# One order table for twelve attention heads in place of two repeated head patterns

## The chip, the cores and the metric

The kernel runs on one core of a Trainium2 chip. The metric is the device time of one launch in microseconds (us). Before the change it is 2595.48 us, the median of three runs (2594.13 to 2596.64).

## What is computed

The kernel is one layer of a small transformer over 8 batches: a tokenizer (Fourier features of 512 points, times a matrix), a text part of 32 rows appended, layer norm, attention with 12 heads, layer norm, and a soft mixture of four experts. The change touches the order of work in attention alone:

```python
def _L0_attn_ref(x, w_qkv, w_o):
    qkv = jnp.einsum('bpv,havn->bhapn', x, w_qkv)          # 8 x 544 x 192, 12 heads of 64
    q, k, v = (qkv[:, :, 0], qkv[:, :, 1], qkv[:, :, 2])
    scores = jnp.einsum('bhqn,bhkn->bhqk', q, k) / scale
    attn = jax.nn.softmax(scores, axis=-1)
    out = jnp.einsum('bhqk,bhkn->bhqn', attn, v)
    return jnp.einsum('bpi,ij->bpj', out.transpose(...), w_o)
h = h + _L0_attn_ref(_layernorm(h, axis=-1), L0_attn_w_qkv, L0_attn_w_o)
```

## The kernel before

The kernel has three phases one after the other: `tok_phase`, `attn_phase`, `ffn_phase`. Each loops over the 8 batches in hardware (`Fori`), so the body of a batch is the same eight times. A batch has 544 rows, cut into five tiles of 128, 128, 128, 128 and 32. Between the phases stands a barrier.

Inside a batch of attention, the work is cut into steps, and each engine gets a list of these steps, in a fixed order. The engines are coupled by semaphores only. A step is named by a letter, a head and a number:

- **Qp.0, Qp.1** (`QK`): queries, then keys, of a pair of heads p. TensorE: ten matmuls into a slot. ScalarE copies the slot rounded to `at_qk_h` (L657), VectorE writes the rest, `at_q_l` or `at_k_l` (L741). SyncE then copies both by ten DMAs into the stacked operands `at_q_s`, `at_k_s`, `at_k_z` (L587, L592, L596), four for Qp.0 and six for Qp.1. ScalarE's next copy into `at_qk_h` waits until the stacking of the pair before has landed (`stacked`).
- **Vt**: values of row tile t, ten matmuls (L821); ScalarE copies them rounded, VectorE writes the rest (L649, L734). The last tile takes four instructions on each of the two, the others two.
- **Sn.i**: scores of head n, row tile i, four matmuls into a slot (L846, L847). VectorE takes the negated row maximum (L748), ScalarE then the exponential into `at_prob` (L663), which frees the slot.
- **Tn.i**: transposes of `at_prob` into a bank (L863 for i = 0, else L868). ScalarE copies to `at_pt_h` (L670), VectorE writes `at_pt_l` (L755), which frees the bank. Tn.0 waits for all exponentials of head n.
- **Pn.t**: product of V with the transposed probabilities, accumulated in `at_o` (L880, L883). Pn.t waits until T up to n.(t+1) is done. After Pn.4 ScalarE copies `at_o` to `at_o_s` (L674).
- **Yn**: output projection of head n (L897), the first four row tiles into a slot, the fifth into a bank. VectorE adds two tiles to `h` (L769), ScalarE scales three (L690), GpSimd adds those (L628).
- **LSt, LMt, LAt** (VectorE): layer norm of the next batch; GpSimd makes `ln_rstd` between LM4 and LA0. **R0, R1** (`TR`) transpose its rows for the next batch, and Q0.0 and Q0.1 at the end of a batch are already those of the next one.

There are two slots and two banks, taken in turn in TensorE's order: a step that needs a slot waits until the slot user before the last is done with it, by `wait_slot_free`, and likewise `wait_bank_free` for the banks. So TensorE's list also decides who waits for whom. The last step of a batch is Y11, and after it the loop turns round.

The order before comes from two patterns, one for even and one for odd heads (`ATTN_STAGES`), which `attn_order` repeats with the head number as offset; `extra_steps` fills the places named E.

Of the kernel before, what the change touches and what calls it, by code (L numbers as in the profile page):

```python
# [24 lines left out]
P = 128  # L25
# [14 lines left out]
NH, HD = 12, 64  # L40
NP = NH // 2
# [359 lines left out]
def take_wait(eng, taken):  # L401
# [8 lines left out]

ATTN_STAGES = {
# [6 lines left out]
}  # L420


def attn_order(engine):


    steps = []
    for n in range(NH + 2):
        for token in ATTN_STAGES[engine][n % 2].split():
            name, i = token[0], int(token[1:] or 0)
            head = n - {"T": 1, "P": 1, "p": 2, "Y": 2}.get(name, 0)  # L430
            if name == "E":
                steps += extra_steps(n, i)
            elif name == "Q":
                if n // 2 + 1 < NP:
                    steps.append(("QK", n // 2 + 1, n % 2))
            elif 0 <= head < NH:
                steps.append(("Y", head) if name == "Y" else ("PV" if name in "pP" else name, head, i))
    return steps


def extra_steps(n, i):

    if n == 0:
        return [("V", i)]
    if n in (6, 7, 8):
        return [(("LS", "LM", "LA")[n - 6], i)]
    if n == 10 and i in (2, 3):
        return [("TR", i - 2)]  # L450
    if n == 11 and i in (2, 3):
        return [("QK", 0, i - 2)]
    return []


def attn_phase(nc, sem, h, lead, wo_d):

    steps, act_steps, dve_steps = (attn_order(engine) for engine in ("tensor", "scalar", "vector"))
    slot_of = {s: i for i, s in enumerate(x for x in steps if x[0] in ("TR", "QK", "S", "Y"))}
    bank_of = {s: i for i, s in enumerate(x for x in steps if x[0] in ("T", "Y"))}  # L460
# [992 lines left out]
```

## Time and profile before

| | |
|---|---|
| median of the runs | 2595.48 us |
| time of the profiled execution | 2593.96 us |
| span in its profile | 2592.2 us |
| TensorE matmul busy | 2411.2 us, 93% of the span |
| VectorE, ScalarE, GpSimd busy | 70%, 58%, 10% |
| mean granted TensorE clock | 0.987 |

The span is the time from the first to the last instruction in the profile; 1.8 us of the execution lie outside it. A busy share is an average over the phases; it does not say which engine another one waits for.

### The profile page before, as it was taken

The numbers are of one execution on the slowest core, as the hardware profiler recorded it, in microseconds if no ns is written. First come the engines' busy times: TensorE is split into PE (matmuls) and PEld (weight loads), VectorE is DVE, ScalarE is ACT, GpSimd is POOL, SyncE is SP. The second block draws the span as 40 slices with busy tenths as digits, with TensorE's granted clock in tenths as the row PEclk, the third lists the DMA queues.
The fourth block names the chain that finished last, engine by engine and source line by source line (L and its number), as shares of the span: only waits on it lengthen the run. The fifth ranks groups of instructions, "written<-read, shape, count | busy, mean of one in ns | idle before, by whom it ended". The sixth has DMA issues, their size and how long they took to land. (4 is left out here: it accounts for less than half of the span.)

```text
span 2592.2 us, 50050 instructions
## 1 busy us (share of the span) xinstructions
PE 2411.2 (93%) x16168; PEld 2231.4 (86%) x16168; DVE 1803.4 (70%) x3339; ACT 1491.3 (58%) x3165; POOL 248.2 (10%) x368
## 2 busy tenths in 40 slices
PE   8999999998989899898998989989789999999999
PEld 8999999997878788888887888888667987898788
DVE  8988888876867778686786867868565345535543
ACT  4444444436767677676776767767554345435442
POOL 0000000010111201011111111111110001001100
PEclk9999999999999999999999999999899999999999
DMA  3000000102212122221212212222300000000000
GB/s 140 21 20 16 20 20 16 31 23 62 66 45 66 45 55 55 48 63 45 66 45 61 59 45 57 53 58 66 130 1 7 6 0 6 6 6 0 6 6 6
DMA packets 52335, 100.48 MB, mean 39 GB/s; under 512 B 9264, under 2 KB 13872, under 8 KB 50864
## 3 DMA queue, kind: packets, MB, share of 16 engines
q1 hardware_dynamic: 52144, 98.11, 14.8%
q8 instruction: 98, 1.61, 0.3%
q14 instruction: 93, 0.76, 0.1%
HBM read 26.49 MB, written 3.34 MB: 12 GB/s over the span
## 5 line engine op out<-in xcount | busy, mean ns | idle before, releaser
L321 PE MATMUL tok_acc<-tok_w,tok_feat 128*128 128x192 f32 x3456 | 565.4, 327 | 10.0 <-ACT tok_feat L258 10.0
L321 PEld LDWEIGHTS tok_acc<-tok_w,tok_feat 128*128 128x128 f32 x3456 | 563.7, 191 | 11.3 <-issue 10.3
L663 ACT ACTIVATE at_prob<-at_slot,at_negmax 128x544 f32<-128x544 f32 (+1 forms) x480 | 340.5, 709 | 150.3 <-DVE at_negmax L748 146.4
L748 DVE TENSOR_REDUCE at_negmax<-at_slot 128x1 f32<-128x544 f32 (+1 forms) x480 | 342.6, 714 | 104.7 <-PE at_slot L847 98.1
L670 ACT ACTIVATE at_pt_h<-at_bank 128x512 fp32r<-128x512 f32 (+3 forms) x672 | 317.0, 487 | 91.7 <-PE at_bank L868 77.4
L868 PE MATMUL at_bank<-ident,at_prob 128*128 128x128 f32 (+1 forms) x1920 | 292.8, 275 | 45.2 <-DVE at_pt_h L755 24.4
L755 DVE TENSOR_TENSOR at_pt_l<-at_bank,at_pt_h 128x512 fp32r<-128x512 f32 (+1 forms) x480 | 290.2, 605 | 51.7 <-ACT at_pt_h L670 44.4
L846 PE MATMUL at_slot<-at_k_s,at_q_s 128*128 128x272 f32 (+1 forms) x960 | 291.9, 323 | 25.2 <-issue 15.5
L868 PEld LDWEIGHTS at_bank<-ident,at_prob 128*128 128x128 f32 (+1 forms) x1920 | 208.1, 132 | 89.7 <-issue 80.7
L628 POOL TENSOR_TENSOR h<-at_scaled,h 128x192 f32 (+1 forms) x288 | 162.8, 593 | 1096.7 <-ACT at_scaled L690 1096.7
L847 PE MATMUL at_slot<-at_k_z,at_q_s 128*128 128x272 f32 (+1 forms) x960 | 260.6, 290 | 0.0
L880 PE MATMUL at_o<-at_pt_h,at_v_s 128*128 128x272 f32 x960 | 253.0, 301 | 0.0
L258 ACT ACTIVATE tok_feat<-tok_turn 128x1024 f32<-128x1024 f32 x96 | 101.5, 1058 | 229.0 <-PE tok_acc L321 204.7
L846 PEld LDWEIGHTS at_slot<-at_k_s,at_q_s 128*128 128x128 f32 (+1 forms) x960 | 168.2, 175 | 44.6 <-issue 17.5
L220 DVE SCALAR_TENSOR_TENSOR tok_turn<-tok_x,tok_freq,tok_whole 128x512 f32<-128x512 f32 x240 | 174.6, 769 | 42.6 <-ACT tok_feat L261 21.0
L883 PE MATMUL at_o<-at_pt_l,at_v_s 128*128 128x272 f32 x768 | 202.2, 288 | 0.0
L880 PEld LDWEIGHTS at_o<-at_pt_h,at_v_s 128*128 128x128 f32 x960 | 174.7, 188 | 2.9 <-DVE at_pt_h L755 1.7
L847 PEld LDWEIGHTS at_slot<-at_k_z,at_q_s 128*128 128x128 f32 (+1 forms) x960 | 168.8, 176 | 4.3
L897 PE MATMUL at_slot<-at_wo,at_o_s 128*128 128x192 f32 x768 | 142.9, 329 | 11.1 <-ACT at_o_s L674 6.4
L883 PEld LDWEIGHTS at_o<-at_pt_l,at_v_s 128*128 128x128 f32 x768 | 145.0, 189 | 0.0
L1265 DVE TENSOR_TENSOR ff_y<-ff_slot,ff_b 128x192 f32<-128x192 f32 x64 | 19.9, 352 | 172.4 <-PE ff_slot L1375 172.4
L1168 ACT ACTIVATE ff_hid<-ff_slot,ff_b 128x256 f32<-128x256 f32 x192 | 73.5, 481 | 111.0 <-PE ff_slot L1294 111.0
(179 smaller groups left out, 4628.6 us busy)
## 6 DMA issues: line engine op xcount, KB each, us to landing
at_k_s<-at_qk_h SPq DMA_DIRECT2D x196, 136.0 KB, 2.4
at_q_s<-at_qk_h SPq DMA_DIRECT2D x98, 136.0 KB, 2.4
at_q_s<-at_q_l SPq DMA_DIRECT2D x98, 136.0 KB, 2.4
at_k_z<-at_k_l SPq DMA_DIRECT2D x98, 136.0 KB, 2.4
tok_x<-in_x_dram SPq DMA_DIRECT2D x40, 256.0 KB, 2.6
tok_w<-in_w_tok_dram SPq DMA_DIRECT2D x4, 1152.0 KB, 9.6
out_dram<-h SPq DMA_DIRECT2D x8, 384.0 KB, 2.7
at_stage<-in_w_qkv_dram SPq DMA_DIRECT2D x2, 1152.0 KB, 11.0
```

Of the source, the lines that this page charges most:

```text
L220: dve.scalar_tensor_tensor(turn[:, s, jj, :], x[:, c, :], freq[:, j:j + 1], whole[:, jj, :], ALU.mult, ALU.subtract).then_inc(turn_ok.sem, 1)
L321: last = pe.matmul(acc[t][:, 0:D], feat[:, s, kind, jj, t * P:(t + 1) * P], w[:, k, :], start=(k == 0), stop=(k == NKU - 1))
L628: pool.tensor_tensor(row, scaled[0:TQ[t], n % 2, t - 2, :], row, ALU.add).then_inc(pool_added.sem, 1)
L663: act.activation(prob[0:tq, n % 2, i, :].rearrange("p (a n) -> p a n", a=2), slot_view(slot_of[step], tq, HALF), ACT.Exp, bias=negmax[0:tq ...
L670: last = act.activation(dst, src, ACT.Copy)
L748: dve.tensor_reduce(negmax[0:tq, n, i:i + 1], slot_view(slot_of[step], tq, HALF), AXXY, ALU.max, negate=True).then_inc(max_ok.sem, 1)
L755: last = dve.tensor_tensor(dst, src, high.bitcast(F32), ALU.subtract)
L846: pe.matmul(slot[0:tq, a, 0:HALF], q_s[:, par, e, q], k_s[:, par, e, k], start=True, stop=False)
L847: last = pe.matmul(slot[0:tq, a, 0:HALF], q_s[:, par, e, q], k_z[:, par, e, k], start=False, stop=True)
L868: last = pe.transpose(bank[0:kw, t * P:(t + 1) * P], prob[:, n % 2, t, (i - 1) * P:(i - 1) * P + kw], ident[:, :])
L880: last = pe.matmul(o_ps[:, a, 0:HALF], v_s[:, t, n, :], pt_h[:, t, q], start=(t == 0), stop=(t == NTILE - 1))
L883: last = pe.matmul(o_ps[:, a, 0:HALF], v_s[:, t, n, :], pt_l[:, t, q], start=False, stop=False)
```

## The change

The two patterns and `extra_steps` go. `ATTN_ORDER` lists the 223 (TensorE), 175 (ScalarE) and 178 (VectorE) steps of a batch one by one, and `attn_order` only splits the text. The steps themselves, their instructions, buffers and DMAs stay as they are. Only the order differs, and with it which step waits for which slot or bank. One line of each new list stands for the rest:

```diff
-ATTN_STAGES = {
-    "tensor": ("S0 p2 p3 E0 p4 S1 T0 T1 S2 T2 E1 Q T3 E2 S3 P0 T4 Y E3 S4 T5 E4 P1",
-               "S0 E0 p2 p3 Q p4 E1 T0 S1 T1 S2 T2 E2 S3 T3 P0 T4 Y S4 T5 E3 E4 P1"),
...
+ATTN_ORDER = {
+    "tensor": (
+        "Q1.0 V0 S0.0 S0.1 V1 S0.2 S0.3 V2 S0.4 V3 V4 S1.0 Q1.1 S1.1 T0.0 T0.1 S1.2 T0.2 T0.3 S1.3 P0.0 "
...
+    "scalar": (
+        "Q1.0 V0 S0.0 S0.1 V1 S0.2 V2 S0.3 V3 S0.4 V4 Q1.1 S1.0 T0.0 T0.1 S1.1 T0.2 S1.2 T0.3 T0.4 S1.3 "
...
 def attn_order(engine):
+    names = {"Q": "QK", "P": "PV", "R": "TR"}
     steps = []
-    for n in range(NH + 2):
-        for token in ATTN_STAGES[engine][n % 2].split():
...
+    for token in ATTN_ORDER[engine].split():
+        name = token.rstrip("0123456789.")
+        steps.append((names.get(name, name), *(int(i) for i in token[len(name):].split("."))))
     return steps
```

Written as steps, TensorE's list of a batch began, before, with `S0.0 V0 S0.1 S0.2 V1 Q1.0 V2 S0.3 V3 S0.4 V4 S1.0 Q1.1 T0.0 S1.1 T0.1`, and ended with `T10.5 Q0.1 P10.1 P10.2 P10.3 P10.4 T11.0 T11.1 T11.2 T11.3 P11.0 T11.4 Y10 T11.5 P11.1 P11.2 P11.3 P11.4 Y11`. It ends now with `T10.5 Y9 P10.3 P10.4 T11.0 T11.1 Q0.1 T11.2 T11.3 P11.0 T11.4 P11.1 T11.5 Y10 P11.2 P11.3 P11.4 Y11`.

Three places show it. First ScalarE at the head of the loop body, before: its first instruction with work is the exponential of S0.0, and ahead of it stands the load of the function table, with no wait ahead of the load.

```order
L698 ISA
L663 ACT_TABLE_LOAD
L663 ACTIVATE at_prob,at_rowsum<-at_slot,at_negmax 128x544 [waits at_max_ok]
L63 ISA
L649 ACTIVATE at_v_s<-at_o 128x6x64 [waits at_v_full]
```

The same place now:

```order
L705 ISA
L63 ISA [waits at_slot_full]
L664 ACT_TABLE_LOAD
L664 ACTIVATE at_qk_h<-at_slot 128x544 [waits at_stacked0]
L63 ISA
L656 ACTIVATE at_v_s<-at_o 128x6x64 [waits at_v_full]
```

The copy of Q1.0 has moved to the front; it waits for two semaphores, and the wait for its slot now stands ahead of the table load.

Second, ScalarE a little later in the batch, before: the copy of the last V tile, then the exponentials of S0.4 and S1.0, then the copy of Q1.1.

```order
L649 ACTIVATE at_v_s<-at_o 32x6x64 [waits at_v_full]
L649 ACTIVATE at_v_s<-at_o 32x6x64 x3
L63 REGISTER_ALU
L663 ACTIVATE at_prob,at_rowsum<-at_slot,at_negmax 32x544 [waits at_max_ok]
L63 REGISTER_ALU
L663 ACTIVATE at_prob,at_rowsum<-at_slot,at_negmax 128x544 [waits at_max_ok]
L63 REGISTER_ALU
L657 ACTIVATE at_qk_h<-at_slot 128x544 [waits at_stacked0,at_slot_full]
```

And now:

```order
L670 ACTIVATE at_prob,at_rowsum<-at_slot,at_negmax 32x544 [waits at_max_ok]
L63 REGISTER_ALU
L656 ACTIVATE at_v_s<-at_o 32x6x64 [waits at_v_full]
L656 ACTIVATE at_v_s<-at_o 32x6x64 x3
L63 REGISTER_ALU
L664 ACTIVATE at_qk_h<-at_slot 128x544 [waits at_stacked0,at_slot_full]
L63 REGISTER_ALU
L670 ACTIVATE at_prob,at_rowsum<-at_slot,at_negmax 128x544 [waits at_max_ok]
```

The exponential of S0.4 went ahead of the long copy, and the one of S1.0 behind the copy of Q1.1.

Third, ScalarE at the end of the batch, before: the copy of Q0.1 (`at_qk_h`), then the copy of `at_o` of head 10, then those of T11.0 and T11.1.

```order
L657 ACTIVATE at_qk_h<-at_slot 128x544 [waits at_stacked1,at_slot_full]
L63 REGISTER_ALU
L674 ACTIVATE at_o_s<-at_o 128x544 [waits at_o_full]
L63 REGISTER_ALU
L670 ACTIVATE at_pt_h<-at_bank 128x4x32 [waits at_bank_full]
L670 ACTIVATE at_pt_h<-at_bank 32x32
```

And now the copy of Q0.1 stands behind the copy of T11.5, the last of the head:

```order
L677 ACTIVATE at_pt_h<-at_bank 32x512 [waits at_bank_full]
L63 REGISTER_ALU
L664 ACTIVATE at_qk_h<-at_slot 128x544 [waits at_stacked1,at_slot_full]
L63 REGISTER_ALU [waits at_rinv_ok]
L63 REGISTER_ALU [waits at_pool_added]
```

What follows this copy (the stacking DMAs for the next batch) moved with it, towards the end of the batch.

## Rows read from the trace of the kernel before

**Rows 1.** Busy time by engine in attention's eight batches
```profile
core 0: us, PE busy (x) PEld busy (x) DVE busy (x) ACT busy (x) POOL busy (x), PEclk, DMA share, GB/s
588.90:1854.80 1265.90, 1165.72 (x8448) 1068.90 (x8448) 930.07 (x1807) 915.25 (x2229) 172.55 (x301) 0.99 0.23 54
```

**Rows 2.** PE's waits in batches 1 to 7: total us, times, longest
```profile
PE at_bank L868 <- DVE at_pt_h L755: 21.3, 57, 0.6
PE at_slot L835 <- ACT at_prob L663: 19.2, 14, 2.1
PE at_slot L846 <- issue: 15.5, 7, 2.7
PE at_bank L868 <- DVE at_pt_l L755: 14.0, 42, 0.8
PE at_slot L897 <- ACT at_o_s L674: 5.6, 7, 0.8
```

**Rows 3.** Timeline of PE, start of batch 2: start, length, [idle before <-releaser]
```profile
907.20 0.39 PE L846 MATMUL at_slot<-at_k_s,at_q_s 128*128 128x272 f32 x1 [2.30 <-issue]
...
918.18 0.34 PE L821 MATMUL at_o<-at_w0h,at_x0h 128*32 128x384 f32 x1
...
919.93 0.29 PE L846 MATMUL at_slot<-at_k_s,at_q_s 128*128 128x272 f32 x1
...
922.72 0.59 PE L835 MATMUL at_slot<-at_x0h,at_w0h 128*128 128x272 f32 x1 [2.12 <-ACT at_prob L663]
...
926.68 0.60 PE L868 MATMUL at_bank<-ident,at_prob 128*128 128x128 f32 x4
...
935.34 0.60 PE L868 MATMUL at_bank<-ident,at_prob 128*128 128x128 f32 x4
```

**Rows 4.** Timeline of ACT, the same stretch
```profile
907.88 1.28 ACT L663 ACT_TABLE_LOAD   x1 [2.25 <-issue]
...
920.13 1.71 ACT L649 ACTIVATE at_v_s<-at_o 32x384 fp32r<-32x384 f32 x4 [1.37 <-PE at_o L821]
921.87 0.70 ACT L663 ACTIVATE at_prob<-at_slot,at_negmax 32x544 f32<-32x544 f32 x1
...
924.71 0.71 ACT L663 ACTIVATE at_prob<-at_slot,at_negmax 128x544 f32<-128x544 f32 x1 [2.04 <-DVE at_negmax L748]
...
925.41 0.61 ACT L657 ACTIVATE at_qk_h<-at_slot 128x544 fp32r<-128x544 f32 x1
```

**Rows 5.** Timeline of DVE, the same stretch
```profile
921.88 2.03 DVE L734 TENSOR_TENSOR at_v_s<-at_o,at_v_s 32x384 fp32r<-32x384 f32 x4 [1.44 <-ACT at_v_s L649]
923.95 0.72 DVE L748 TENSOR_REDUCE at_negmax<-at_slot 128x1 f32<-128x544 f32 x1
```

**Rows 6.** Timeline of PE, its first scores in the first batch
```profile
588.90 0.60 PE L846 MATMUL at_slot<-at_k_s,at_q_s 128*128 128x272 f32 x1 [6.60 <-DMA at_k_z<-at_k_l]
```

**Rows 7.** End of batch 2: SyncE's stacking of Q0.1, PE's T10.0, Y11 and next batch
```profile
1050.60 3.13 SPq L592 DMA_DIRECT2D at_k_s<-at_qk_h  x4
1053.77 1.25 SPq L596 DMA_DIRECT2D at_k_z<-at_k_l  x2
...
1038.94 0.71 PE L863 MATMUL at_bank<-ident,at_prob 128*128 128x128 f32 x5
...
1060.94 1.54 PE L897 MATMUL at_slot<-at_wo,at_o_s 128*128 128x192 f32 x8 [0.81 <-ACT at_o_s L674]
...
1064.98 0.39 PE L846 MATMUL at_slot<-at_k_s,at_q_s 128*128 128x272 f32 x1 [2.17 <-issue]
```

**Rows 8.** All DMAs into `at_k_z`
```profile
DMA to landing us min/median/max: 2.3/2.4/2.7
```

**Rows 9.** Stretches of batch 2: clock after a stall, and heads 3 to 10
```profile
922.70:926.10 3.40, 3.38 (x16) 3.32 (x16) 1.97 (x5) 1.32 (x3) 0.00 (x0) 0.50 0.00 0
944.50:1037.50 93.00, 88.15 (x666) 81.49 (x665) 74.40 (x149) 71.58 (x177) 15.44 (x27) 1.00 0.24 55
```

**Rows 10.** GpSimd's longer instruction between LM4 and LA0: duration ns min/median/max
```profile
L376 POOL TENSOR_TENSOR ln_rstd<-ln_rstd x8: 1191/1192/1198, 686.7 to 1794.5; 128x5 f32<-128x5 f32 x8
```

More of the change, by code:

```diff
@@ L403, in take_wait @@
     eng.sem_inc(taken, 1)
-ATTN_STAGES = {
[6 rows of a table removed]
+ATTN_ORDER = {
+    "tensor": (
[12 rows of a table added]
+    "scalar": (
[10 rows of a table added]
+    "vector": (
[10 rows of a table added]
 }
 def attn_order(engine):
+    names = {"Q": "QK", "P": "PV", "R": "TR"}
     steps = []
-    for n in range(NH + 2):
-        for token in ATTN_STAGES[engine][n % 2].split():
[L429 to L437, printed above, removed]
-    return steps
[L441 to L453, printed above, removed]
+    for token in ATTN_ORDER[engine].split():
+        name = token.rstrip("0123456789.")
+        steps.append((names.get(name, name), *(int(i) for i in token[len(name):].split("."))))
+    return steps
 def attn_phase(nc, sem, h, lead, wo_d):
```

34 rows, old and new, of tables (ATTN_ORDER, ATTN_STAGES) are left out of this document.

## The prediction

> **What bounds the kernel now.** I read the busy times by stage first. The change lies in attention's eight batches, 1265.9 us of the span, in which PE is busy 1165.7 us, DVE 930.1 and ACT 915.3 [rows 1]. So 100 us are all that PE idles there, and no order of steps can win more. The other phases keep their instructions and their order, and I leave them at no change. Then I read whom PE waits for. In batches 1 to 7, 21.3 and 14.0 us go to a transpose that waits for VectorE to empty a bank, 19.2 us to a projection that waits for an exponential, 5.6 us to Y11 behind its copy, and 15.5 us stand as "issue" [rows 2]. The last is the loop turning round: 2.30 us ahead of batch 2 [rows 3], 2.17 ahead of batch 3 [rows 7]. The reader should see that most waits are short, on a chain of three engines with two slots and two banks, and that one is long: 2.12 us before Q1.1, once a batch [rows 3].
>
> That one can be followed. Q1.1 takes the slot of S0.4, whose exponential ran at 921.87, since ScalarE first did the last V tile, which takes 1.71 us [rows 4]. VectorE is then 2.03 us in the rest of V4 and gets to the maximum of S1.0 only at 923.95, so the exponential of S1.0 starts at 924.71 and the copy of Q1.1 at 925.41 [rows 4, 5]. All three engines start head 1 late.
>
> **The change, part by part.** No instruction is added or removed. Costs are waits that go and come. I walk through the new lists with durations from rows, time 0 being PE's first matmul of the batch. On PE a V step spans 918.18 to 919.93, so 1.75 us [rows 3]; per matmul that is 0.175, and I take 1.25 us for a Q step and 0.5 for an S step, a little less in proportion because their matmuls are 272 columns wide and not 384. An exponential takes 0.8 us until its slot is free (from 921.87 to PE's start at 922.72 it is 0.85), a copy of Q 0.61, a maximum 0.72 [rows 3 to 5].
>
> *Head of the batch.* The table load of 1.28 us [rows 4] is in every batch. Before, it started 0.68 us after PE and stood beside S0.0's maximum. Now it stands behind the wait for Q1.0's slot. PE has Q1.0 done at 1.4, the load ends at 2.7, the copy at 3.4, VectorE's rest at 4.1. S0.1 takes that slot again and could start at 3.5 (Q1.0, V0, S0.0 before it), so it waits 0.7 us. I take those 0.7 as paid in every batch.
>
> The Trainium skill ("ScalarE: Activation LUTs", "Table sets: the hidden batching unit") gives about 2.7 us for one such load and speaks only of how many loads there are, which this change leaves at one a batch. By its figure S0.1 would wait 2.1 us, 11 us more in eight batches. The row says 1.28, and by the row the place of the load matters although the number does not change.
>
> *Up to head 1.* From 4.2 PE runs without a wait: S0.1, V1, S0.2, S0.3, V2, S0.4, V3, V4, S1.0 (at 13.2) and Q1.1 (13.7 to 15.1), since S0.4's exponential now comes ahead of V4's copy. The long wait moves to S1.1: ScalarE copies V4 (13.4 to 15.1), then Q1.1 (to 15.8), then does S1.0 (to 16.5), so S1.1 waits from 14.9 to 16.55. That is 1.6 us where 2.12 stood. But VectorE no longer has the maximum of S1.0 behind V4, which it ends at 17.15, and T0.0, which waits for that, starts at 17.2, T0.1 at 17.75. Before, T0.1 (926.68) started 19.5 us into the batch [rows 3], with the same steps done. So 1.7 us are won there. Walking on, T1.1 comes at 26.1 where it was at 28.1 (935.34 [rows 3]), with the same steps done: 2.0 us a batch. Eight batches give **16 us**. Bounds: 1.0, if the short waits behind T0.0 all get as long as I find the longest of them (0.5), and 2.7, the long wait gone altogether and with it one wait for a bank of the longest kind (0.6 [rows 2]).
>
> *First batch.* PE waited 6.60 us for the stacked keys at 588.90 [rows 6]. The new list puts Q1.0 and V0 ahead of S0.0 and these need no stacked operand, so they run inside the wait: 1.25 + 1.75 = **3 us**, once. Bounds 0 (ScalarE's copy of Q1.0 still waits for the stacking) and 5, since the wait leaves PE at the lower clock and both steps would have been slower.
>
> *Heads 2 to 9.* Between 944.5 and 1037.5 PE is busy 88.15 of 93.0 us [rows 9]. In a walk through one pair of heads (S6.0 to S8.0) the waits for banks and slots came out as frequent as before. The new list has 16 places where a transpose stands directly behind a transpose, the old one 9. Each such place shortens the cover that a bank has to be emptied. Against this, VectorE's maxima and ScalarE's exponentials are better staggered. I take **0**, with bounds of +2 us a batch (half of the idle) and -1.5.
>
> *End of the batch.* Before, T10.0 to Y11 took 1038.94 to 1060.94, 22.0 us [rows 7]. Q0.1 now goes in between T11.1 and T11.2, where PE waited for banks, and P11.1 between T11.4 and T11.5. My walk gives 21.2 us against 21.5 for the same steps before (S11.1 stands ahead of T10.0 now). With errors of some tenths I take 0.5 us a batch, **4 us**; bounds -0.5 and +1.
>
> *DMAs.* SyncE's order of issue is unchanged; its times move with the Q steps. The stacking of pair 0 for the next batch starts when Q0.1 is copied. That copy ends 17.7 us after T10.0 in my walk. From the copy to the last landing it takes 3.13 us for four issues, 1.25 for two, and 2.4 after the second of those: about 6.2 us [rows 7, 8], so it lands at 23.9. Y11 starts at 20.5 and the next batch 4.04 us later (1060.94 to 1064.98 [rows 7]), at 24.5. The copy of Q1.0, which waits for this landing, can't start before 27.2, S0.0 on PE before 27.5. So 3.3 us of cover are left, and it costs nothing. Each microsecond beyond that would cost one, in seven batches. Behind that copy on ScalarE stands all of V0 and S0.0. The layer norm steps move on VectorE to earlier places and cost nothing. GpSimd's longer instruction between LM4 and LA0 takes 1.19 us [rows 10]; VectorE has T7.0 and T7.1 between them now, two maxima's worth of time (1.4 us), and without that cover LA0 would hold T7.2 up by as much.
>
> *Sum.* 16 + 3 + 0 + 4 = 23 us. The profiled execution took 2593.96 us (span 2592.2), so 2571 us. The median lies 1.5 us above it: **2572 us**.
>
> **The rivals.** *The middle gains too.* The waits in heads 2 to 9 fall by half, 2 us a batch, 16 us in all: 2556 us. For it: seven of the eight batches show the same short waits at the same places, 35.3 us for banks in total [rows 2], which a list without a repeated pattern can take one by one. Against it: more transposes back to back. Chance 0.25.
>
> *The head start is given back.* PE passes T1.1 two microseconds earlier, but the chain over banks sets the pace, so VectorE and ScalarE absorb it by head 3. Then only the first batch and a part of the end stay: 2588 to 2595 us. For it: DVE and ACT are busy 74.4 and 71.6 of 93.0 us [rows 9] and latency, not load, limits. Against it: both engines start head 1 earlier as well, since V4 is behind them earlier. Chance 0.12.
>
> *Slower: transposes back to back.* A bank comes free 0.6 (transpose) + 0.6 (copy) + 0.7 (rest) = 1.9 us after its transpose starts, if neither engine is busy. With two transposes in a row and one step of 0.5 behind them the third waits up to 0.9 us, where a step between each pair hides half of it. Seven more such places at 0.5 us are 3.5 us a batch. It decides from 2.9 us a batch on, since 23 us are to be eaten up: at 3.5 the time is 2600 us. For it: the largest wait of PE is this one [rows 2]. Against it: at some of those places the old list waited too. Chance 0.10.
>
> *The stacking for the next batch comes too late.* If Q0.1's copy slips by more than 3.3 us, PE idles ahead of S0.0; at 6 us of slip, 2.7 us in seven batches, 19 us: about 2591 us. Chance 0.05. The clock is a last unknown: after the wait at 922.72 it was granted at 0.50 for 3.4 us [rows 9], the lower of its two levels (1.2 GHz), and 3.4 us at that level can cost up to 1.7 us each. The long stall of 1.6 us is followed by a half-idle stretch, so I expect about as many falls as before; two in every batch or none would move the sum by some 10 us.
>
> **How the numbers follow.** The forecast case has a chance of 0.48; its own range, from the bounds of its terms taken together by half, is 2562 to 2583. With the other cases the range is 2549 to 2592, which leaves out the far side of the first rival and the slower one. A change within 0.2% (5 us) is about what a measurement of this kernel can't tell from none. Faster by more needs 2590 or less: 0.48 + 0.25, and 0.07 of the given-back and late cases: 0.80. Within: 0.09. Slower: 0.11.
>
> **What would show it.** In the profile of the changed kernel, the wait at the first projection of a batch behind an exponential (19.2 us in seven batches) is gone or under 5 us, and scores wait for an exponential about 1.6 us a batch instead. The table load starts 1.4 us or more after PE's first matmul, and S0.1 waits for DVE about 0.7 us. The batch period goes from 157.8 us (907.20 to 1064.98 [rows 3, 7]) to 155.3. The first S0.0 has Q1.0 and V0 ahead of it. The wait for banks stays near 35 us. The prediction is wrong if the bank waits change by more than 10 us either way, or if a wait for a DMA stands ahead of Q1.0's copy.

## The result and the profile after

The changed kernel takes 2564.54 us (median of four runs, 2562.71 to 2566.01), the kernel before 2594.81 beside it on the same chip. The ratio is 0.9882, 95% interval 0.9865 to 0.9899: 30.3 us are gone, where 23 were forecast. The profiled execution has a span of 2560.9 us (before 2592.2).

First the busy time by stage, the row that answers to [rows 1]. It begins at PE's first step of batch 1, which is now Q1.0.

```profile
core 0: us, PE busy (x) PEld busy (x) DVE busy (x) ACT busy (x) POOL busy (x), PEclk, DMA share, GB/s
583.70:1824.40 1240.70, 1165.17 (x8448) 1069.63 (x8448) 927.72 (x1808) 918.45 (x2231) 172.35 (x301) 0.99 0.24 57
```

PE does the same 8448 matmuls in the same 1165 us. The stretch is 25.2 us shorter, and all of that was idle time: 75.5 us of it are left where 100.2 stood. Five more microseconds lie ahead of it, in the first batch's wait. Whom PE waits for in batches 1 to 7, to be laid beside [rows 2] (us in total, times, longest):

```profile
PE at_slot L842 <- issue: 18.8, 7, 2.9
PE at_slot L853 <- ACT at_prob L670: 15.5, 35, 1.4
PE at_bank L875 <- DVE at_pt_l L762: 10.4, 42, 0.3
PE at_slot L904 <- ACT at_o_s L681: 5.6, 7, 0.8
...
PE at_bank L875 <- DVE at_pt_h L762: 1.5, 7, 0.2
...
PE at_slot L853 <- DVE at_q_l L748: 1.0, 3, 0.6
```

Three things are to be seen. The projection's wait for an exponential (19.2 us) is off the list; scores wait instead, 15.5 us, of which the longest comes once a batch. The waits for banks fell from 35.3 to 11.9 us, which the forecast put at "near 35". And the turn of the loop, "issue", grew from 15.5 to 18.8. The places in batch 2, PE's timeline as in [rows 3]: the first matmul, S0.1, S1.1, T1.1.

```profile
897.12 0.59 PE L842 MATMUL at_slot<-at_x0h,at_w0h 128*128 128x272 f32 x1 [2.78 <-issue]
...
902.59 0.39 PE L853 MATMUL at_slot<-at_k_s,at_q_s 128*128 128x272 f32 x1 [0.28 <-DVE at_q_l L748]
...
915.02 0.39 PE L853 MATMUL at_slot<-at_k_s,at_q_s 128*128 128x272 f32 x1 [1.41 <-ACT at_prob L670]
...
924.82 0.60 PE L875 MATMUL at_bank<-ident,at_prob 128*128 128x128 f32 x4
```

S1.1 waits 1.41 us for the exponential of S1.0, and T1.1 comes 27.7 us into the batch, where it came at 28.1. The first matmul lasts 0.59 us, where before it lasted 0.39 [rows 3]: the granted clock, the third number from the end, is at its lower level (1.2 GHz) here.

```profile
897.10:899.20 2.10, 2.08 (x9) 2.08 (x10) 0.00 (x0) 0.00 (x0) 0.00 (x0) 0.50 0.06 16
```

ScalarE at the head of the same batch, as in [rows 4]:

```profile
899.86 1.28 ACT L664 ACT_TABLE_LOAD   x1 [4.79 <-PE at_slot L842]
901.15 0.63 ACT L664 ACTIVATE at_qk_h<-at_slot 128x544 fp32r<-128x544 f32 x1
```

The table load begins 2.74 us into this batch (0.68 before), directly behind Q1.0's last matmul. Part of the 2.74 is the lower clock, at which Q1.0 takes 2.63 us. In batch 5, the one behind whose turn the clock did not fall, PE's first matmul is at 1362.27 and Q1.0 takes 1.53; ScalarE's table load, then PE's S0.1:

```profile
1363.90 1.28 ACT L664 ACT_TABLE_LOAD   x1 [3.43 <-PE at_slot L842]
...
1366.63 0.39 PE L853 MATMUL at_slot<-at_k_s,at_q_s 128*128 128x272 f32 x1 [0.58 <-DVE at_q_l L748]
```

At full clock the load begins 1.63 us into the batch and S0.1 waits 0.58; in the seven other batches that wait is between nothing and 0.28. The first batch on PE, as in [rows 6]:

```profile
583.79 0.39 PE L842 MATMUL at_slot<-at_x0h,at_w0h 128*128 128x272 f32 x1 [0.65 <-DMA at_wo<-in_w_o_dram]
...
589.73 0.60 PE L853 MATMUL at_slot<-at_k_s,at_q_s 128*128 128x272 f32 x1 [2.67 <-DMA at_k_z<-at_k_l]
```

Q1.0 and V0 stand inside the wait for the stacked keys, of which 2.67 us are left. And the stacking of Q0.1 on SyncE at the end of batch 1, as in [rows 7], with PE's Y11 beside it:

```profile
889.66 2.38 SPq L599 DMA_DIRECT2D at_k_s<-at_qk_h  x4
892.08 1.24 SPq L603 DMA_DIRECT2D at_k_z<-at_k_l  x2
...
892.48 1.54 PE L904 MATMUL at_slot<-at_wo,at_o_s 128*128 128x192 f32 x8 [0.81 <-ACT at_o_s L681]
```

The two issues of `at_k_z` end 0.8 us into Y11, so the transfers run while the loop turns round. Before, they were issued 6 us ahead of Y11.

The table that the rest goes by is worked out from the traces: mean position in batches 1 to 7 from PE's first matmul of the batch, us; the turn is from the end of Y11 to the next first matmul (mean of six, ahead of batches 2 to 7), the period is the mean of six as well; the last column counts the stretches of 3.4 us at clock 0.50 in those batches, and how many of them begin within 2 us of the batch's start. Two of the twelve in "new middle and end" last 6.8 us.

| kernel | T1.1 | T10.0 | Y11 | turn | period | falls (at the head) |
|---|---|---|---|---|---|---|
| before | 28.58 | 132.18 | 154.18 | 2.23 | 158.38 | 8 (2) |
| changed | 27.32 | 129.96 | 150.48 | 2.66 | 154.95 | 6 (6) |
| new head only | 27.07 | 130.49 | 152.50 | 2.10 | 156.42 | 5 (5) |
| new middle only | 28.59 | 131.39 | 153.73 | 2.18 | 157.87 | 9 (2) |
| new end only | 29.14 | 132.75 | 154.55 | 2.86 | 159.45 | 10 (5) |
| new middle and end | 29.92 | 132.74 | 153.26 | 2.87 | 158.01 | 12 (7) |
| S0.0 first | 26.34 | 128.96 | 149.48 | 2.78 | 154.22 | 3 (3) |
| Q0.1's copy early | 26.72 | 129.37 | 149.69 | 2.01 | 153.59 | 1 (1) |
| all three together | 26.70 | 129.36 | 149.67 | 2.16 | 153.62 | 5 (5) |

With the new middle, S11.1 (0.58 us) stands ahead of T10.0, so its T10.0 is to be read 0.6 lower. In the changed kernel the period is 3.4 us shorter: 1.26 at the head, 1.54 in the middle, 0.90 at the end, less 0.43 at the turn (3.3 in all; the positions are means of seven batches and the period of six). Six periods make 20.6 us, the time from the span's start to batch 1 is 7.0 shorter, the last batch 2.7: 30.3 by the end of the last Y11.

T1.1 also shows what a fall at the start of a batch costs, by comparing batches of one kernel. In the kernels whose first step is Q1.0 and whose T0.0 waits as before (changed, head alone, Q0.1's copy early) it comes 26.5 to 26.6 us into a batch without a fall and 27.2 to 27.7 into one with it. In the kernel before it comes at 28.0 in the one batch without any, at 27.95 to 28.35 in the four whose only fall lies behind the wait at Q1.1, and at 29.7 in the two with another at the start.

### The profile page after: what moved, and what is told of

The parts are those of the page before. It is cut to its first block and busy times, and to the rows that moved or that the text cites. A ratio compares the mean times of both kernels' runs of the same rounds, so it can differ in the third digit from the quotient of the medians.

```text
span 2560.9 us, 50050 instructions
## 1 busy us (share of the span) xinstructions
PE 2410.3 (94%) x16168; PEld 2231.8 (87%) x16168; DVE 1800.0 (70%) x3339; ACT 1493.0 (58%) x3165; POOL 248.0 (10%) x368
## 5 line engine op out<-in xcount | busy, mean ns | idle before, releaser
L875 PE MATMUL at_bank<-ident,at_prob 128*128 128x128 f32 (+1 forms) x1920 | 291.1, 274 | 19.1 <-DVE at_pt_l L762 11.9
L887 PE MATMUL at_o<-at_pt_h,at_v_s 128*128 128x272 f32 x960 | 262.2, 309 | 1.9 <-DVE at_pt_h L762 1.8
L220 DVE SCALAR_TENSOR_TENSOR tok_turn<-tok_x,tok_freq,tok_whole 128x512 f32<-128x512 f32 x240 | 174.6, 768 | 43.4 <-ACT tok_feat L261 21.8
```

The lines of the kernel that those rows point to most:

```text
L220: dve.scalar_tensor_tensor(turn[:, s, jj, :], x[:, c, :], freq[:, j:j + 1], whole[:, jj, :], ALU.mult, ALU.subtract).then_inc(turn_ok.sem, 1)
L875: last = pe.transpose(bank[0:kw, t * P:(t + 1) * P], prob[:, n % 2, t, (i - 1) * P:(i - 1) * P + kw], ident[:, :])
L887: last = pe.matmul(o_ps[:, a, 0:HALF], v_s[:, t, n, :], pt_h[:, t, q], start=(t == 0), stop=(t == NTILE - 1))
```

## The experiments

The order of a batch was cut into a head (to T1.1), a middle (to T10.0) and an end, which old and new lists share as sets of steps on each engine.

**Head alone.** The new list to T1.1, then the old one.

```diff
 "tensor":
-    S0.0 V0 S0.1 S0.2 V1 Q1.0 V2 S0.3 V3 S0.4 V4 S1.0 Q1.1 T0.0 S1.1 T0.1 ...
+    Q1.0 V0 S0.0 S0.1 V1 S0.2 S0.3 V2 S0.4 V3 V4 S1.0 Q1.1 S1.1 T0.0 T0.1 ...
     (from S2.2 on as before)
```

> New order up to T1.1 on all three engines, the old one from there on; nothing is left out. Theory (gains are local to their stretch, as read from the two traces: first batch about 6 us, each later batch 1.3 us up to T1.1 less 0.45 us more at the turn of the loop): 11 to 12 us faster than before, about 2583 us. Rival (the early start of ScalarE and VectorE is what shortens the middle): 20 us or more, 2575 us or less. Rival (the middle gives the head start back): 5 us, 2590 us.

Measured: 2575.51 us, ratio 0.9926 (0.9912 to 0.9940), 19.4 us off. The period is 1.96 shorter (11.8 us in six), the way to batch 1 5.9. PE's waits in batches 1 to 7:

```profile
PE at_bank L876 <- DVE at_pt_h L763: 18.4, 48, 0.6
...
PE at_bank L876 <- DVE at_pt_l L763: 14.4, 41, 0.8
PE at_slot L854 <- ACT at_prob L671: 11.2, 14, 1.4
```

The bank waits stay at 32.8 us of 35.3, so the head is not where those went.

**Middle alone.** The old list to T1.1 and from T10.0 on, the new one between.

```diff
 "tensor":
-    ... S2.2 T1.2 Q2.0 T1.3 S2.3 P1.0 T1.4 Y0 S2.4 T1.5 P1.1 S3.0 ...
+    ... S2.2 T1.2 Q2.0 P1.0 T1.3 S2.3 P1.1 Y0 T1.4 S2.4 P1.2 T1.5 ...
```

> Old order up to T1.1 and from T10.0 on, the new one between; nothing is left out. Theory (local): the middle wins by itself 1.5 us a batch, 12 us, about 2583 us. Rival (the middle is only faster because the engines come in earlier): within 3 us of before. Rival (it is slower alone, as transposes stand back to back more often): over 2596 us.

Measured: 2590.03, 0.9981 (0.9972 to 0.9990), 4.8 us off.

```profile
PE at_bank L876 <- DVE at_pt_h L763: 15.2, 26, 1.3
PE at_slot L854 <- issue: 15.2, 7, 2.4
PE at_slot L843 <- ACT at_prob L671: 14.9, 7, 2.1
PE at_bank L876 <- DVE at_pt_l L763: 8.2, 34, 0.3
```

The bank waits fall to 23.4 us. By T10.0 a batch is 1.4 us ahead (0.79 in the table and 0.6 for S11.1), and the seam to the old end gives 0.9 of it back. The projection's wait for an exponential is still there, 2.1 once a batch.

**End alone.** The new list from T10.0 on.

```diff
 "tensor":
-    ... T10.5 Q0.1 P10.1 P10.2 P10.3 P10.4 T11.0 T11.1 T11.2 T11.3 P11.0 ...
+    ... T10.5 Y9 P10.3 P10.4 T11.0 T11.1 Q0.1 T11.2 T11.3 P11.0 T11.4 P11.1 ...
```

> Old order up to about T10.0, the new one for the last two heads; nothing is left out. Theory (local): 0.9 us a batch, 7 us, about 2588 us. If the longer turn of the loop (0.45 us in seven batches) hangs on the end of the batch and not on its first step, only 4 us, about 2591 us. Rival (end wins nothing alone): 2595 us.

Measured: 2598.45, 1.0017 (1.0008 to 1.0026): 3.6 us slower. T10.0 to Y11 takes 21.8 us, 0.2 less than before. The turn takes 2.86, and the clock falls at the head of five batches. S0.0 is the first step of a batch here, and PE's waits put the turn down to the stacked keys. Below that row, from the turn to batch 2, the two issues of `at_k_z` (they begin at 904.2 and 904.8), the time until they land, and S0.0:

```profile
PE at_slot L854 <- DMA at_k_z<-at_k_l: 20.4, 7, 3.3
...
L604 SPq DMA_DIRECT2D at_k_z<-at_k_l x2: 595/596/597, 904.2 to 904.8; - x2
DMA to landing us min/median/max: 2.4/3.2/4.0
...
909.20 0.39 PE L854 MATMUL at_slot<-at_k_s,at_q_s 128*128 128x272 f32 x1 [2.78 <-DMA at_k_z<-at_k_l]
```

The name is misleading. The row names the semaphore that rose last of those that S0.0 waits for, but that was not what held S0.0: the second transfer landed at 908.8 and S0.0 starts 0.4 us later. In the first batch, where S0.0 does wait for this landing, it starts 0.04 us behind it (588.85 and 588.90 in the kernel before). Here it is 0.41 to 0.54 us behind in all seven turns, and TensorE's first instruction of the new pass, which waits for nothing, comes 0.11 to 0.24 us behind the landing. So the keys are there when the pass begins. What the new end costs here is the longer turn, as in the changed kernel, and the falls of the clock: T1.1 comes at 29.4 to 29.8 us in the five batches with a fall at the start and at 28.05 in the two without. The part that was to give 4 us costs as much.

**Middle and end, old head.** The edit is the second and third diff together.

> Old order up to T1.1, the new one from there on; nothing is left out. With the head alone at -19.4 us, the middle alone at -4.8 and the end alone at +3.6, the parts add to -20.6 where the whole wins 30.3. Theory (the new end needs the new middle before it: the middle alone gave 0.9 us a batch back at its seam, the end alone won 0.2 and not 0.9): together -1.4 -0.9 us a batch, +0.5 for the turn of the loop and up to 0.5 for falls of the clock, so -10 us, about 2584. Rival (the missing 10 us come from the head with the new end): -1 us, the sum of the two, about 2593.

Measured: 2587.39, 0.9968 (0.9957 to 0.9979), 8.0 us off, with the same long turns (2.87 us). PE's waits name `at_k_z` here too, and S0.0 again starts 0.38 to 0.56 us behind the landing. So the head brings 22.8 on top of it (2587.39 to 2564.54), against 19.4 alone. The parts alone add up to 20.6 of 30.3: they lean on one another.

**S0.0 ahead of Q1.0 and V0**, on all three engines, in the changed kernel. It was to ask what the place of the table load costs. It moves a second thing with it: S0.1 now takes the slot of S0.0 and no longer that of Q1.0.

```diff
-    "tensor": "Q1.0 V0 S0.0 S0.1 V1 ...
+    "tensor": "S0.0 Q1.0 V0 S0.1 V1 ...
-    "scalar": "Q1.0 V0 S0.0 S0.1 V1 ...
+    "scalar": "S0.0 Q1.0 V0 S0.1 V1 ...
-    "vector": "Q1.0 S0.0 S0.1 ...
+    "vector": "S0.0 Q1.0 S0.1 ...
```

> The new order, but S0.0 again ahead of Q1.0 and V0 on all three engines. Theory: the first batch waits for the stacked keys again and loses about 4 us of its gain, the table load has no wait ahead of it, and the turn of the loop is back at 2.2 us from 2.7; with 7 times 0.45 won and 4 lost the time is within 2 us of the changed kernel, 2563 to 2567. Rival (the wait at the turn does not depend on the first step): 4 us slower, 2568. Rival (the table load behind the wait costs its 0.7 us in every batch): 2560 or less.

Measured: 2558.36, 0.9864 (0.9849 to 0.9879), 6.2 us under the changed kernel. The first batch loses 2.9 (161.8 to 158.9 from the prologue's last matmul to batch 1), T1.1 comes 0.98 us earlier in the others. Three falls of the clock fewer are part of that; in batches without one it comes at 25.7 here and at 26.6 in the changed kernel, 0.8 us earlier. How much of the 0.8 is the load's place and how much the slot of S0.1, this run doesn't tell. The turn did not go back to 2.2 us, as was expected, but takes 2.78; PE's waits put it down to `at_k_z`, and as above S0.0 starts 0.39 to 0.58 us behind the landing.

**V0 ahead of Q1.0**, on TensorE and ScalarE.

```diff
-    "tensor": "Q1.0 V0 S0.0 S0.1 V1 ...
+    "tensor": "V0 Q1.0 S0.0 S0.1 V1 ...
```

> The new order, but V0 ahead of Q1.0 on TensorE and ScalarE. The table load then stands ahead of V0's copy with no wait before it. Theory (S0.1 waits for Q1.0's slot, whose copy now comes behind V0's): within 3 us of the changed kernel, since what the load no longer costs the later copy does. Rival (the load's place costs 0.7 us a batch): 5 us faster. If the turn of the loop goes from 2.7 back to 2.2 us, its length hangs on Q1.0's own waits, 3 us faster.

Measured: 2566.94, 0.9900 (0.9883 to 0.9916): nothing gained. ScalarE's table load and PE's S0.1 in batch 1, which starts at 740.54:

```profile
741.05 1.28 ACT L657 ACT_TABLE_LOAD   x1 [2.19 <-issue]
...
745.37 0.40 PE L854 MATMUL at_slot<-at_k_s,at_q_s 128*128 128x272 f32 x1 [1.05 <-DVE at_q_l L749]
```

The load is early here, 0.51 us into the batch and beside PE's work. But Q1.0's copy now stands behind V0's, and S0.1, which takes its slot, waits longer than before: 1.05 us where 0.58 stood. So an early load wins only if no other wait takes its place. The profile also shows the price of a fall: T1.1 comes at 27.0 to 27.1 us in the four batches without one and at 28.4 to 28.6 in the three with one, 1.5 us each. The falls came behind turns of 2.33, 2.36 and 2.52 us and not behind those of 2.41, 2.47, 2.82 and 3.10.

**T0.0 waits for all V tiles but the last.** The dependence of T0.0 on V4 in VectorE's list is weakened to what it needs.

```diff
-                            v_l.wait(pe, b, NTILE)
+                            v_l.wait(pe, b, NTILE - 1)
```

> The new order; T0.0 waits for the rest of V3, the last reader of its bank, in place of the rest of V4. Nothing is left out. Theory (S1.1 comes last before T0.0, and T0.0 waits only 0.3 us longer than it): 0.3 us a batch, 2 us faster than the changed kernel. Rival (the bank waits behind T0.0 set the pace there): no change.

Measured: 2559.66, 0.9867 (0.9850 to 0.9883), 4.9 us under the changed kernel's first runs and level with its repetition beside this run (below), so no gain. T1.1 comes 0.5 us earlier in the mean, with three falls in place of six; in batches without one it comes at 26.5, 0.1 us earlier, where 0.3 was expected.

**T0.0 and T0.1 ahead of S1.1**, on top of that.

```diff
-    "tensor": ... S1.0 Q1.1 S1.1 T0.0 T0.1 S1.2 ...
+    "tensor": ... S1.0 Q1.1 T0.0 T0.1 S1.1 S1.2 ...
-    "scalar": ... V4 Q1.1 S1.0 T0.0 T0.1 S1.1 ...
+    "scalar": ... V4 T0.0 S1.0 Q1.1 T0.1 S1.1 ...
```

> As t00_wait, and T0.0 and T0.1 go ahead of S1.1 on TensorE, so they run where PE waited 1.4 us for the exponential of S1.0; on ScalarE the copies follow (V4, T0.0, S1.0, Q1.1, T0.1, S1.1). Theory: up to 1.4 us a batch, 8 to 11 us faster than the changed kernel, about 2555. Rival (VectorE's two microseconds on V4 hold everything behind it, so that the wait only moves to S1.2 and T0.2): under 3 us.

Measured: 2564.00, 0.9882 (0.9866 to 0.9899), nothing gained, as the rival had it. In place of 1.41 us ahead of S1.1, PE waits 0.68 there and 0.50 ahead of S1.2, and T1.1 in the batch without a fall stays at 26.5.

**The changed kernel again**, without an edit.

> The changed kernel once more, as the base of the three runs beside it: 2564.5 us within 2 us.

Measured: 2558.37, 2559.56 and 2564.70 us in three runs, ratio 0.9874 (0.9854 to 0.9894); a fourth took 9166.96 us, no cause was seen, and it is left out. With the first four runs, the changed kernel spans 2558.4 to 2566.0 us. Differences of some 5 us between variants mean nothing here, and that holds for the two kernels above, for V0 first and nearly for S0.0 first. The profile has five falls in place of six.

**Only ScalarE's copy of Q0.1 early**, in the changed kernel: it returns from behind T11.5 to behind T11.1, and with it the stacking.

```diff
 "scalar":
-    ... T11.1 T11.2 ... T11.5 Q0.1 Y10 ...
+    ... T11.1 Q0.1 T11.2 ... T11.5 Y10 ...
```

> The new order, with nothing changed but ScalarE's copy of Q0.1, which goes from behind T11.5 to right behind T11.1. Theory (stacking packets in the way of the turn): the turn goes from 2.66 back to 2.2 us, 3 us faster, and fewer falls of the clock at the head; against it T11.2's copy is 0.2 us later. About 2560. Rival: turn unchanged, 2 us slower for the later copy.

Measured: 2552.72 us (2550.67 to 2554.57, five runs), 0.9836 (0.9823 to 0.9850). This is the fastest version: 11.8 us under the changed kernel and 6.8 under the middle one of its repetition; by the ratios, which compare each with the kernel before beside it, 10 to 12 us. Every one of its runs lies below every run of the changed kernel, and the expectation was 2560. SyncE and PE at the end of its batch 1:

```profile
883.29 2.38 SPq L600 DMA_DIRECT2D at_k_s<-at_qk_h  x4
887.27 1.10 SPq L604 DMA_DIRECT2D at_k_z<-at_k_l  x2
...
889.87 1.54 PE L905 MATMUL at_slot<-at_wo,at_o_s 128*128 128x192 f32 x8 [0.81 <-ACT at_o_s L682]
...
894.06 0.39 PE L843 MATMUL at_slot<-at_x0h,at_w0h 128*128 128x272 f32 x1 [2.33 <-issue]
...
894.06:896.10 2.04, 2.04 (x14) 2.04 (x15) 0.00 (x0) 0.41 (x1) 0.00 (x0) 1.00 0.08 16
```

The stacking is issued before Y11 begins and lands 1.6 us ahead of Y11's end. PE does 14 matmuls in the first 2.04 us of batch 2 at a granted clock of 1.00; the changed kernel did 9 in 2.10. The table splits it: 0.65 us a turn, 0.60 up to T1.1, where all falls but one are gone (without a fall T1.1 comes at 26.5 to 26.6 in both), and 0.2 at the end; 1.36 in six batches is 8 us, and the first and the last batch have it too. The fewer falls are no chance of the profiled execution: the mean granted clock is 0.992 to 0.995 in the five runs here and 0.989 to 0.991 in the seven of the changed kernel.

**The reverse in the kernel before.** Only the copy of Q0.1 goes late, behind T11.4, on ScalarE and VectorE.

```diff
 "scalar":
-    ... S11.4 Q0.1 P10.4 ... T11.4 Y10 ...
+    ... S11.4 P10.4 ... T11.4 Q0.1 Y10 ...
```

> The kernel before, with nothing changed but the place of Q0.1 on ScalarE and VectorE: behind T11.4 and ahead of Y10, so its stacking DMAs are still in flight when the loop turns, and land before S0.0 waits for them. TensorE's order is the old one. Theory (the fetch of instructions at the turn queues behind stacking packets): the turn goes from 2.2 to 2.5 us or more, in seven batches 2 to 4 us, and the clock falls at the head of more batches, up to 1.6 us each, 3 to 12 us slower than before. Rival (the longer turn belongs to the new list's last TensorE steps): turn and time unchanged.

Measured: 2596.46, 1.0003 (0.9994 to 1.0012). The stacking lands up to 0.2 us ahead of Y11's end here, not 2.2 to 2.5 behind it, so the transfers are over when the loop turns: turn 2.35, three falls at the head and not two. It doesn't decide; the delay was smaller than the one it was to copy.

**All three together**: the early copy, S0.0 first and the weaker wait of T0.0.

> All that won or should win: the new order, S0.0 ahead of Q1.0 and V0 on all engines, T0.0 with the shorter wait, and Q0.1's copy behind T11.1 on ScalarE. Theory: s00_first's 2558 less 2 us for T0.0 and 3 for the turn, 2553. Rival (the gains share one cover, the wait of S1.1 for head 1): no better than 2557.

Measured: 2555.33, 0.9845 (0.9832 to 0.9859), no better than the early copy alone. The first batch loses 3 us again, and the clock falls in five heads where it fell in one. Its best batch has a period of 152.4.

## Where the prediction was right and where it was wrong

*Head of the batch: right in its steps, a little too high in size.* The long wait went from Q1.1 to S1.1, at 1.41 us where 1.6 were walked out. The table load starts 1.63 to 2.74 us into the batch, and S0.1 waits 0.58 for DVE in the batch at full clock, against 0.7. T1.1 comes 1.26 us earlier in the changed kernel and 1.51 with the head alone, where the term was 2.0. The other part went into the lower clock at the start, of which the term had nothing: with one fall in place of six (Q0.1's copy early) T1.1 comes 1.86 earlier than before the change. As for the place of the table load: S0.1's wait of 0.58 and the 0.8 us of S0.0 first, which moves more than the load, agree with the 0.7; no run moves the load alone. The Trainium skill ("ScalarE: Activation LUTs", "Table sets: the hidden batching unit") looks at the number of loads, and the number is unchanged. Its 2.7 us for one load count a drain, a second instruction behind it, as well; for the load by itself the same page (section "What ACT_TABLE_LOAD costs") gives about 1283 ns. The trace agrees with that, 1.28 us, and shows no drain behind it: the copy starts 0.01 us after the load's end.

*First batch: the term of 3 us was too small, and its upper bound was nearly right.* From the prologue's last matmul S0.0 starts after 6.6 us in both kernels, and Q1.0 and V0 are done by then. T1.1 comes after 31.09 where it came after 37.22: 6.1 us, of which 1.3 are the ordinary gain of a head and 4.9 the first batch's own. The two steps are 3.1 of it. The rest fits the clock, though no run shows it by itself: before, PE left the wait of 6.60 at the lower level (S0.0's first matmul lasts 0.60 [rows 6]) and stayed there for 6.1 us, now for 3.4, and from S0.0 to S0.1, with V0 between, it took 4.27 us where it takes 2.67 in the mean of the other batches. V0 now runs ahead of the wait, at a granted clock of 1.00. The prediction had this as the reason for its bound of 5 and took 3 all the same.

*Heads 2 to 9: the step that failed.* I took 0 after a walk through one pair of heads, and the text said that bank waits would stay near 35 us and that a change of more than 10 would make it wrong. They fell by 23 us in the changed kernel, 12 with the middle alone. It is the first rival, at a chance of 0.25: 1.5 us a batch, 2.0 in the rival. More transposes stand back to back and still wait less (none longer than 0.3 us, where 0.8 stood): the third rival's walk, at up to 0.9 us for the third transpose, did not come true. Which of the moved steps took the waits away stays open; the middle alone shows that about half of the fall belongs to the middle's own order. The walk covered one pair of twelve heads.

*Head start given back: it was not.* T1.1 to T10.0 keeps the lead in the changed kernel (1.26 at T1.1, 2.8 at T10.0 by the same steps), and with the head alone too (1.51 and 1.69).

*End of the batch: too low for the end itself, and right as a net by luck.* The 0.5 was for T10.0 to Y11, which gives 0.9 in the changed kernel; the turn, for which the prediction had nothing, takes 0.4 of it. Alone the new end gives 0.2, and the turn takes 0.6. The rival in which the stacking comes too late for its reader (0.05) happened nowhere: even with S0.0 as the first step the keys land ahead of the new pass's first instruction.

*"It costs nothing": wrong, and by a way that I had not looked at.* The stacking was to land 23.9 us after T10.0, Y11 to start at 20.5. Y11 starts at 20.5, and the stacking lands 2.2 to 2.5 us after Y11's end, 24.7 to 25.0 after T10.0: about one of the 3.3 us of cover is used up, and S0.0 never waits for it. But the transfers now lie across the turn of the loop. The turn is 0.43 us longer, 2.5 to 2.9 us, and behind it the clock fell in six batches of seven. Moving one copy on one engine gives some 10 us back. So the order of the change holds a mistake of that size, which the forecast took as free.

*Sum.* Forecast 16 + 3 + 0 + 4 = 23. The profile gives about 10 for the head (eight times 1.26), 4.9 for the first batch, 12.3 for the middle, 7.2 for the end, less 3 for seven turns: 31.5, against 31.3 in the span. The head was too high, the middle, the first batch and the end too low, and a cost at the turn was missing. That the total came within 8 us of the forecast is in part luck: an error of +6 at the head and a missing cost of 3 stand against errors of -2, -12 and -3.

*Still open.* What decides whether the clock falls in a given batch: at turns of 2.16 in the mean it fell five times in one kernel, at 2.01 once in another, and with V0 first the two longest turns had no fall behind them. So the length of the idle time alone does not decide it. And why the head brings 22.8 us on the new rest and 19.4 on the old one: by T1.1 it brings 2.60 us a batch there and 1.51 here. The falls go the same way. With the old head all seven starts of the new rest have one, at about 1.5 us each, against two of seven on the old rest; with the new head a fall costs 0.7 to 1.1. No run holds the clock fixed.

## What to carry to other kernels

A walk through one period of a long list tells where the one long wait goes, and not what becomes of a hundred short ones; for these keep the gain of halving them in the forecast as a case of its own, or walk the whole list. A DMA that lands in time for its reader may still lie in the way of something else, so look at what else moves while it runs, the end of a hardware loop above all. And after a change that won, move single steps back: here one of 576 gave some 10 us on top of 30. Last, a wait that the profile puts down to a semaphore needs one more look: how long after that semaphore's rise did the engine start? Here 0.04 us meant that it had waited for it, and 0.4 that it had not.

## What the runs showed of the hardware

**The turn of the loop follows the fetch of instructions.** The trace has a DMA queue for instructions. Around the end of batch 1 (892.3 to 897.1) of the changed kernel and of batch 2 (1060.9 to 1065) of the one before; packets, MB, share of the time of 16 engines:

```profile
## 3 DMA queue, kind: packets, MB, share of 16 engines
q1 hardware_dynamic: 293, 0.50, 46.1%
q8 instruction: 1, 0.02, 1.7%
q14 instruction: 2, 0.02, 1.0%
issues: line engine op xcount, KB each, median us to landing
at_k_z<-at_k_l SPq DMA_DIRECT2D x2, 136.0 KB, 3.2
```

```profile
## 3 DMA queue, kind: packets, MB, share of 16 engines
q8 instruction: 1, 0.02, 1.5%
q14 instruction: 2, 0.02, 1.3%
```

Each turn has one packet of 16 KB on q8. Before the change it starts 0.6 to 0.7 us ahead of Y11's end in six turns of seven and takes 0.9 to 1.2 us; with the late stacking it starts 0.2 to 0.3 ahead and takes up to 1.5; with the early copy 0.7 to 0.8 ahead again. In all 21 turns of these three kernels PE's first matmul comes 1.6 to 1.95 us after the end of that packet (1.5 to 2.0 in all 98 turns of the fourteen traces), while the packet's end itself lies anywhere from 0.1 to 1.2 us after Y11's. The landing of the stacking is no such fixed distance ahead (0.3 to 0.5 us in the changed kernel, 3.4 to 3.9 with the early copy, 8 and more before). The one long turn of the kernel before, 2.69 us, has the late packet too (0.12 ahead), with no transfer of the kernel beside it. That the packet waits behind the stacking's 293 is what these numbers suggest; no run moved the packet by itself.

The reverse stands in the trace more plainly. In all 56 turns of the eight traces with the new end's late stacking, four large packets of its last transfer come behind the q8 packet, the first of them within 0.04 us of its end, while the other large packets are over 0.4 to 0.5 us after Y11's end. So the first of the two `at_k_z` transfers lands 2.4 us after its issue, as elsewhere [rows 8], and the second 3.8 to 4.1 us after it in the changed kernel (3.2 is the median of the two). The landing follows the packet, and that is why it comes so regularly 0.3 to 0.6 us ahead of PE's first matmul and looks like the thing that PE waits for.

**What a fall of the clock costs depends on where it comes.** It lasts 3.4 us at 0.50, so 1.7 us of matmuls at most. By T1.1 a fall at the start of a batch costs 1.5 us with V0 first and about as much in the kernel before (29.7 against 28.2), and 0.7 to 1.1 in the changed kernel, where S0.1's wait (0.58 us without a fall, 0 to 0.28 with one) takes up a part. Behind the wait at Q1.1, where all engines are late, it costs at most 0.4 (28.0 to 28.4 against 28.0, one batch without any). In the kernel before six of eight falls came there, in the changed one all six behind the turn.

**A load of the function table has a place.** It is placed ahead of the first activation of the loop body, behind the first of its two waits. Before, it was over 1.96 us into the batch; now at 2.9 where the clock did not fall and at up to 4.0 where it did, in each case with Q1.0's data ready and waiting. With V0 or S0.0 first it begins 0.2 to 0.5 us into the batch again. It is the same instruction of 1.28 us, and only its place has changed.
